# Second phase of a decoder layer: four rounds of eight turns written out, instead of one round and a loop of three

## What was changed

The function that drives the turns no longer makes a loop on the engines. It repeats the eight turns four times at build time, so the round number `n` is a number and no register, and every wait count and row address behind it is a constant. The work, the order of the turns, the buffers, the semaphores and the load of two chunks at the head of rounds 1 to 3 stay.

```diff
         def turns(eng, turn):
 
-            for cc in range(B * NC):
-                turn(cc, cc, cc, 0)
-            if NB > 1:
-                with eng.Fori(1, NB) as n:
-                    for cc in range(B * NC):
-                        turn(n * (B * NC) + cc, cc, LAST, n)
+            for n in range(NB):
+                for cc in range(B * NC):
+                    turn(n * (B * NC) + cc, cc, LAST if n else cc, n)
             for cc in range(LAST):
                 turn(NCH + cc, cc, None, NB)
```

## The program it belongs to

```python
x = layernorm(x + mamba3_block(x))                      # first phase
x = layernorm(x + xattn(x, ctx_512, Wq, Wk, Wv, Wo, bo))  # second phase, from here on
x = layernorm(x + ffn(x))

def xattn(q, kv):            # 16 heads of 64, 77 rows of context
    return softmax(qh @ kh.T * 64**-0.5) @ vh @ Wo + bo

def ffn(x):                  # 512 -> 2048 -> 512, activations rounded to 127 steps a row
    h = bitlinear(layernorm(x), w1, b1)
    return bitlinear(layernorm(gelu(h)), w2, b2)
```

## The kernel as it stood

| what | value |
|---|---|
| median of three runs | 2620.95 us (2619.61 to 2622.09) |
| time of the profiled execution | 2620.46 us |
| span of its profile | 2618.7 us |
| mean granted TensorE clock | 0.982 of full speed |
| busy in the span: TensorE, VectorE, ScalarE, GpSimd | 95%, 83%, 69%, 40% |
| second phase | about 1700 us to the end |
| first turn of the loop on VectorE | from about 1888.8 us |
| end of the loop on VectorE | about 2501.8 us |

### Its profile

The page is one execution under the profiler, slowest core; times in us unless marked ns, Lnnn a source line. Parts: engine busy times, 40 slices in busy tenths (PEclk is TensorE's granted clock), DMA queues, the critical chain, the costliest instruction groups (busy, mean ns, idle before and its releaser), DMA issues. The chain is left out here.

```text
span 2618.7 us, 51215 instructions
## 1 busy us (share of the span) xinstructions
PE 2500.3 (95%) x18661; PEld 1592.8 (61%) x18722; DVE 2172.1 (83%) x4015; ACT 1808.8 (69%) x2864; POOL 1051.4 (40%) x1238
## 2 busy tenths in 40 slices
PE   7999999999999999999999999869999999999984
PEld 4555566566566556566566656557777677767742
DVE  7999788788889888888989978527888888878876
ACT  7887588587587687587677757415777677767763
POOL 1223233233232232333333323214667666666752
PEclk9999999999999999999999999989999999999998
DMA  6553344343343343253244234050000000000000
GB/s 191 183 170 135 129 141 134 121 144 102 123 141 114 130 149 130 89 177 134 100 180 151 87 120 137 17 225 14 18 23 25 22 22 21 14 30 22 18 13 17
DMA packets 98970, 255.84 MB, mean 98 GB/s; under 512 B 10400, under 2 KB 40224, under 8 KB 89376
## 3 DMA queue, kind: packets, MB, share of 16 engines
q1 hardware_dynamic: 98720, 252.54, 28.3%
HBM read 214.23 MB, written 38.27 MB: 96 GB/s over the span
## 5 line engine op out<-in xcount | busy, mean ns | idle before, releaser
L986 DVE SCALAR_TENSOR_TENSOR m_xbc<-m_raw,m_cw,m_xbc 128x512 f32<-128x512 f32 x960 | 810.4, 844 | 140.0 <-ACT m_xbc L755 118.7
L212 PE MATMUL m_pj<-m_xs,m_wp 128*128 128x512 f16 x1536 | 584.3, 380 | 0.6 <-ACT m_xbc L755 0.6
L214 PE MATMUL m_pj<-m_xs,m_wp 128*128 128x512 f16 x1536 | 583.6, 380 | 0.0
L213 PE MATMUL m_pj<-m_xs,m_wp 128*128 128x512 f16 x1536 | 583.4, 380 | 0.0
L415 POOL COPY m_tails<-m_raw 128x3 f32<-128x3 f32 x320 | 91.2, 285 | 752.3 <-ACT m_xbc L755 752.0
L754 ACT ACTIVATE m_raw<-m_pj 128x512 f32<-128x512 f32 x320 | 188.8, 590 | 193.0 <-PE m_pj L214 192.5
L214 PEld LDWEIGHTS m_pj<-m_xs,m_wp 128*128 128x128 f16 x1536 | 150.6, 98 | 182.3 <-issue 1.9
L212 PEld LDWEIGHTS m_pj<-m_xs,m_wp 128*128 128x128 f16 x1536 | 153.8, 100 | 160.6 <-issue 8.7
L760 ACT ACTIVATE m_xbc<-m_xbc 128x512 f32<-128x512 f32 x320 | 200.9, 628 | 72.8 <-DVE m_xbc L986 71.5
L755 ACT ACTIVATE m_xbc<-m_pj,m_cb,m_cw 128x512 f32<-128x512 f32 x320 | 246.7, 771 | 0.0
L213 PEld LDWEIGHTS m_pj<-m_xs,m_wp 128*128 128x128 f16 x1536 | 150.7, 98 | 152.9 <-issue 1.6
(11 more groups left out here) (245 smaller groups left out, 5861.8 us busy)
## 6 DMA issues: line engine op xcount, KB each, us to landing
m_wp<-parts SPq DMA_DIRECT2D x56, 1536.0 KB, 8.5
m_cumB<-cums SPq DMA_DIRECT2D x64, 512.0 KB, 3.8
m_ecB<-ecums SPq DMA_DIRECT2D x128, 128.0 KB, 3.1
parts<-m_wp SPq DMA_DIRECT2D x8, 1536.0 KB, 7.8
m_xin<-in_x SPq DMA_DIRECT2D x8, 1024.0 KB, 11.3
m_xr<-in_x SPq DMA_DIRECT2D x8, 1024.0 KB, 7.2
late<-in_w1T SPq DMA_DIRECT2D x16, 512.0 KB, 5.4
x<-m_xr SPq DMA_DIRECT2D x32, 256.0 KB, 2.0
```

The source lines that it names most:

```text
L212: eng.matmul(out, ahi(k), bhi(k), start=(k == 0), stop=False)
L213: eng.matmul(out, ahi(k), blo(k), start=False, stop=False)
L214: mm = eng.matmul(out, alo(k), bhi(k), start=False, stop=(k == n - 1))
L986: dve.scalar_tensor_tensor(out=acc, in0=raw[t % 2][:, k:k + T], scalar=cw[:, ch:ch + 1, k], in1=acc, op0=ALU.mult, op1=ALU.add).then_inc(S ...
```

## Forecast, written ahead of the run

TensorE was taken to bound the second phase, with no slack. Removing two jumps' losses, 5.33 + 6.54 = 11.87 us, from 2620.95 us gave 2609.1 us, range 2606.5 to 2611.5 us; the other phase and the drain stay.

## On the chip

The kernel now needs 0.53% less time.

The written-out kernel takes 2607.82 us (2605.30 to 2609.35, six runs) where the kernel before takes 2621.11 us (2619.45 to 2624.66, six runs). The ratio is 0.9947, with a 95% interval of 0.9936 to 0.9958, so it is faster by 0.53%, or 11 to 17 us. The profiled execution has a span of 2606.4 us against 2618.7 us, 12.3 us less.

What follows compares the result with a forecast made beforehand.

Steps and rivals of the forecast that it cites:

- TensorE sets the pace, so the loop's register work is not waited for: Second phase: TensorE busy 49.74 of 50 us; constants for registers give at most 0.02 us a turn, under 0.5 us.
- Two jumps cost 5.33 and 6.54 us: Second phase's loop: turns holding the jumps back take 30.38 and 31.59 us; writing them out gains 11.87 us.
- The contrary case: Straight code of 24 more turns starves an engine, 5 us in each of three rounds: about 2624 us; slower 0.02.

Runs made afterwards that it cites:

- the short loop: Written-out kernel plus a two-pass loop around one semaphore increment on VectorE heading rounds 1, 2 and 3: 2610.28 us, ratio 0.9962 to the kernel before.

## Looking back

### Why the prediction was right

**The main cause.** The kernel before lost its time at the two jumps back of VectorE's loop, and nowhere else in the loop. With the loop kept on VectorE alone the kernel took 2621.3 us, as long as before (ratio 1.0002); with the loop kept on every engine but VectorE it took 2607.9 us, as short as the written-out kernel's 2607.8 us. With the loop and its registers left as they were and only one instruction more on VectorE, a hint at the head of each pass that names the coming jump and its target, it took 2609.4 us. Since 3.2 us of a stop of 4.1 us disappear when the target is named early, I read them as a wait for the code behind the jump. The rest, 0.85 us, is of the size of a jump over a few instructions, which was measured at 0.7 us in the written-out kernel.

The trace of the kernel before has transfers of instructions there too. In the 8 us around the first stop, 2086 to 2094 us, one of its two instruction queues carries this (packets, MB, share), one of the two packets between 2090 and 2092 us and one behind; VectorE goes on at 2093.1 us. The view does not name the engine that they are for:

```profile
q14 instruction: 2, 0.02, 0.6%
```

The written-out kernel has no instruction packet at all in that stretch. The kernel with the hint has one between 2090 and 2092 us too, but its VectorE goes on at 2089.59 us, before it. So the packets fit the reading and do not prove it: that the hint makes the code come earlier is inferred from the shorter stop.

Not every engine's jump has such a stop. It is 4.1 us on VectorE, whose pass has 665 instructions, and on GpSimd, whose pass has 131, there is no gap at the jump, since line 1547 is already the new pass:

```profile
2089.14 1.27 POOL L1573 TENSOR_TENSOR a_big<-a_big,a_b 128x512 f32<-128x512 f32 x1 [0.66 <-DVE a_big L1912]
2090.37 4.50 POOL L1547 TENSOR_TENSOR a_big<-a_big,a_g 128x2048 f32<-128x2048 f32 x1
```

**The prediction, point by point.**

- *TensorE sets the pace, so the loop's register work is not waited for; under 0.5 us in all.* Right in kind. With registers but no jump back the kernel took 2609.1 us, and its turns at the places of the jumps 25.07 and 25.08 us. A cost as small as 0.5 us cannot be told from none by these runs.
- *Two jumps cost 5.33 and 6.54 us, which is the gain of 11.87 us.* Right. The two turns that held the jumps are 25.03 and 25.04 us now, so the jumps gave 11.9 us of the 12.3 us by which the profiled spans differ. The medians differ by 13.3 us, and the interval of the ratio, 11 to 17 us, holds both numbers. The few tenths between the profiled pair's 11.9 and 12.3 us are sums of things that move from run to run, the drain among them (1.2 us shorter) and the first phase (1.1 us longer); none of them was isolated.
That closes both sums to 0.1 us. Not in the second sum are two small things on TensorE that nearly cancel: its own jump held its new pass back by 0.2 us, and it then stood still for VectorE for 3.70 us, where it was 3.95 us at the first.
- *The contrary case: the straight code starves an engine for 5 us a round.* It did not happen, though the instructions did come by transfers: the written-out kernel's two instruction queues moved 2.44 and 0.75 MB in its span, 64 bytes for each of its 49839 recorded instructions. The longest turns of rounds 1 to 3 are two of 25.20 us.

What the forecast left out is a transfer at the same place: the first two chunks of a round are loaded at its head, in both kernels. As a cause it falls, since the written-out kernel keeps these loads and has no stop. Whether they made VectorE's stop longer, which fell beside them, was not tried. TensorE's own jump, told of below, takes 3.49 us at a time (2081.7 to 2085.2 us) when the DMA engines are busy for 2% and these loads are not yet issued, so a stop of this length does not need them.

### What to carry to other kernels

In a loop on the engines, look at the first instruction of a pass on each engine: idle time called "issue" there, with nothing that is waited for, was the jump back here. It was paid on VectorE, whose pass is long (665 instructions) and which jumped only when its last instruction was done (it ends at 2089.07 us, the branch is recorded at 2089.2 us); TensorE jumped with 16 and 17 matmuls still to start, and hid stops of 3.49 and 3.82 us but for 0.2 us. That the wait ahead of the jump makes this difference is my reading: no run takes the wait away. The stop counted where the pacing engine waited for the one that stopped: here one loop of five cost everything (2621.3 us with it alone, 2607.9 us with the other four), so writing out VectorE's stream alone, or hinting its jump (2609.4 us), was enough. Where a stop empties TensorE, look at the granted clock behind it too: here the lower clock added 1.35 and 2.5 us to stops of 4.1 us.

### What the runs showed of the hardware

- A jump back of VectorE over its pass of 665 instructions stopped it for 4.1 us; with the hint it cost 0.85 us, and a jump over a few instructions 0.7 us. In the records of the short loop, 0.20 us lie between the start of the branch that jumps and the next instruction, 0.10 us behind the branch that leaves the loop, and the rest are the counter's set-up and the two passes.
- The stop was seen behind long passes only: behind the jumps of SyncE, GpSimd and ScalarE, with passes of 67, 131 and 273 instructions in the trace, the next instruction starts after 0.17 to 0.29 us; behind VectorE's it is 3.9 us and 4.0 us. Lengths between a few instructions and 665 were not tried on one engine.
- TensorE's pass is longer still, about 3,950 instructions, and its jump does stop the part of the engine that issues, for 3.49 and 3.82 us, where it costs 0.2 us at most. In the kernel before, the jumps of the loop's line are recorded like this (PEldq is the part of TensorE that issues, DVEq that of VectorE; shortest, median and longest duration in ns, then first and last start in us):

```profile
L1449 PEldq COMPARE_BRANCH  x3: 83/3493/3820, 2081.7 to 2494.4; - x3
L1449 DVEq COMPARE_BRANCH  x3: 55/63/72, 2089.2 to 2501.9; - x3
```

  The two jumps that TensorE takes last 3.49 and 3.82 us, the one that leaves the loop 0.08 us. During the first two, 16 and 17 matmuls that were issued before still start, 0.22 us apart. At the first jump the new pass follows them without a gap, at 2085.47 us, 25.05 us after the same matmuls of the turn before; at the second it starts 0.2 us late. On VectorE the stop stands behind the record of the jump instead.
- After a stop of 3.7 to 4.0 us TensorE went down in clock both times, to 0.50 of full speed; after one of 0.60 and one of 0.67 us, in the kernel with the hint, the granted clock stayed at 1.00.
